# Gated FFN with cross attention: the second normalisation of x split by batch, W0 maxima placed between the steps of the root

**Trace summary.** How to read it: one execution, slowest core, us unless ns; L and a number is a source line. 1 busy time by engine, 2 the same in 40 slices (tenths; PEclk the granted TensorE clock), 3 DMA queues, 4 the chain that set the end, 5 groups by cost and what they waited for, 6 DMA issues and landing times.

```text
span 100.9 us, 1807 instructions
## 1 busy us (share of the span) xinstructions
PE 83.8 (83%) x605; PEld 55.1 (55%) x605; DVE 85.1 (84%) x179; ACT 73.1 (72%) x119; POOL 71.9 (71%) x77
## 2 busy tenths in 40 slices
PE   0019989999999954389999989999989999999950
PEld 0014543443666523276876665767567867778730
DVE  0599999999988999999999999999939999990221
ACT  5008989999969768139999699699699497744520
POOL 6145309999999477269999999999999999500000
PEclk9999999999999997555799999999999999999999
DMA  2999999910000000000000000000000000005023
GB/s 54 365 372 320 367 378 386 405 60 6 0 0 0 0 0 0 6 0 0 0 3 0 3 0 6 0 0 0 0 0 10 0 0 0 0 6 208 0 104 104
DMA packets 4857, 7.99 MB, mean 79 GB/s; under 512 B 366, under 2 KB 2415, under 8 KB 4848
## 3 DMA queue, kind: packets, MB, share of 16 engines
q1 hardware_dynamic: 4848, 7.87, 21.9%
HBM read 6.82 MB, written 1.05 MB: 78 GB/s over the span
## 4 chain that ended last, share of the span: by engine, by line
PE 52%; DVE 29%; ACT 8%; issue 5%; DMA 3%; DVEq 0%; SPq 0%; ACTq 0%
PE fbank L818 10%; PE tbank L795 8%; PE ebank L834 7%; PE abank L834 7%; PE tbank L796 7%; PE abank L818 5%; DVE stats L373 5%; DVE sbank L427 5%; DVE zz L454 4%; DMA xs<-in_x 3%; DVE xs L382 3%; ACT cq L601 2%; PE fbank L809 2%; DVE cs L454 2%; ACT big L640 2%
## 5 line engine op out<-in xcount | busy, mean ns | idle before, releaser
L317 POOL TENSOR_SCALAR_AFFINE_SELECT diag<-amf 128x1024 bf16<-128x1024 f32 (+1 forms) x25 | 26.7, 1073 | 7.4 <-DVE amf L436 7.4
L327 POOL TENSOR_TENSOR tt<-zz,big 128x512 f16<-128x512 f32 (+1 forms) x23 | 25.7, 1133 | 6.9 <-ACT big L640 6.8
L795 PE MATMUL tbank<-diag,tt 128*128 128x128 bf16 x166 | 23.4, 231 | 5.8 <-DVE tt L464 3.1
L795 PEld LDWEIGHTS tbank<-diag,tt 128*128 128x128 f16 x166 | 16.8, 103 | 12.6 <-issue 6.3
L796 PE MATMUL tbank<-diag,big 128*128 128x128 bf16 x166 | 23.3, 230 | 0.0
L640 ACT ACTIVATE big<-zz 128x1024 f16<-128x1024 f32 (+1 forms) x15 | 14.8, 990 | 10.3 <-DVE zz L454 10.3
L427 DVE TENSOR_REDUCE sbank<-w0s 128x8 f32<-128x1024 bf16 (+1 forms) x15 | 17.0, 1141 | 5.2 <-DMA w0s<-in_L_ffn_W 3.5
L796 PEld LDWEIGHTS tbank<-diag,big 128*128 128x128 f16 x166 | 17.2, 104 | 0.6 <-issue 0.3
L327 POOL TENSOR_TENSOR tt<-cs,big 128x512 f16<-128x512 f32 (+1 forms) x13 | 14.8, 1155 | 0.0
L640 ACT ACTIVATE big<-cs 128x1024 f16<-128x1024 f32 (+1 forms) x10 | 10.0, 1000 | 2.3 <-DVE cs L454 2.3
L818 PE MATMUL fbank<-w0t,xt 128*128 128x512 f32 x32 | 10.9, 477 | 0.0
(11 more groups left out here) (106 smaller groups left out, 154.9 us busy)
## 6 DMA issues: line engine op xcount, KB each, us to landing
cs<-in_ctx SPq DMA_DIRECT2D x4, 512.0 KB, 5.9
w0s<-in_L_ffn_W SPq DMA_DIRECT2D x7, 256.0 KB, 7.7
w1s<-in_L_ffn_W SPq DMA_DIRECT2D x4, 448.0 KB, 8.9
xs<-in_x SPq DMA_DIRECT2D x2, 512.0 KB, 4.2
out<-xs SPq DMA_DIRECT2D x3, 256.0 KB, 2.4
out<-xs SPq DMA_DIRECT2D x2, 128.0 KB, 1.8
prow<-in_L_xattn_x_scale SPq DMA_DIRECT2D x2, 0.0 KB
prow<-in_L_xattn_x_zp SPq DMA_DIRECT2D x2, 0.0 KB
```

The costliest lines, as they stand in the source:

```text
L317: pool.affine_select(out=diag[:, g % BUFS, 0:n, :], in_=src, compare_op=ALU.is_equal, fill=0.0, base=0, pattern=[[0, n], [-1, P]], channel ...
L327: pool.tensor_tensor(tt[:, g % BUFS, cols], ZZ[g % len(ZZ)][:, cols], big[:, g % BUFS, cols], ALU.subtract).then_inc(t_pool, 1)
L795: pe.matmul(dst, tt[:, q, cols], diag[:, q, c0 + c, :], start=True, stop=False)
```

**Old kernel.**

| what | value |
|---|---|
| median of 3 runs | 102.9 us (102.71 to 102.99) |
| profiled execution, its time | 102.66 us |
| its span in the trace | 100.9 us |
| TensorE busy | 83.8 us (83%) |
| VectorE busy | 85.1 us (84%) |
| ScalarE busy | 73.1 us (72%) |
| GpSimd busy | 71.9 us (71%) |
| mean granted TensorE clock | 0.947 of full speed |

**Computes.**

```python
x = x + tanh(g_xattn) * (fake_quant(layernorm(x)) @ fake_quant(ctx))
X = layernorm(x).astype(bf16)
Xd, W0d, W1d = (quant_dequant_fp8(v) for v in (X, W0, W1))   # scale = max|128 chunk| / 448
D = gelu(Xd @ W0d.T + bias0).astype(bf16)
E = quant_dequant_fp8(D) @ W1d.T + bias1
x = x + tanh(g_ffn) * E.astype(bf16)
```

**Change tried.** The second layer norm is done in two halves. After attention is added to the tiles of batch 0, their root is taken alone, then x of batch 0 is normalised and quantised; the same follows for batch 1 with a second root. The four-column-wide root steps become two-column-wide, twice. Between the first four steps of each root stand the maxima of one W0 group, two chunks at a time. The order of the groups becomes W0 0 to 3, x of batch 0 (group 4), W0 4 (group 5), x of batch 1 (group 6), W0 5 and 6, and the rest as it was. Jobs 0 to 3 stand behind group 4, jobs 4 and 5 behind group 6, and one job behind each of the groups 7 to 16; the tiles 2 and 3 take their first two column blocks before any tile takes the later ones. The fills behind groups 4, 5 and 6 are four each; that of five behind group 4 goes. ScalarE's order follows, with the gelus of jobs 0 to 3 around the `large` of group 5.

```diff
--- before.py
+++ after.py
@@ -46,7 +46,7 @@
     xg = [("x", k, 0, 2 * HC) for k in range(TT // 2)]
     w1 = [("w1", h, c, n) for h in range(HC) for c, n in parts]
     dg = [("d", i, c, n) for i in range(TT) for c, n in parts]
-    groups = w0[:5] + xg + w0[5:] + w1 + dg
+    groups = w0[:4] + xg[:1] + w0[4:5] + xg[1:] + w0[5:] + w1 + dg
     units = []
     for kind, k, c0, n in groups:
         if kind in ("w0", "x"):
@@ -79,11 +79,11 @@
 
     COLS = [(c, min(UNIT, IC - c)) for c in range(0, IC, UNIT)]
     JOBS = [(i, c, w) for c, w in COLS[:2] for i in (0, 1)]
-    JOBS += [(i, c, w) for c, w in COLS[2:] for i in (0, 1)]
-    JOBS += [(i, c, w) for c, w in COLS for i in (2, 3)]
+    JOBS += [(i, c, w) for c, w in COLS[:2] for i in (2, 3)]
+    JOBS += [(i, c, w) for r in (0, 2) for c, w in COLS[2:] for i in (r, r + 1)]
     unit_at = {u[0:2] if u[0] in ("w0", "x") else u: first_unit[g] + j for g in range(G) for j, u in enumerate(units[g])}
-    slots = list(range(XG[0] + 1, D0 + 1))
-    jobs_at = {g: [n for n in range(len(JOBS)) if n * len(slots) // len(JOBS) == g - slots[0]] for g in slots}
+    jobs_at = {XG[0]: [0, 1, 2, 3], XG[1]: [4, 5]}
+    jobs_at.update({XG[1] + 1 + n: [6 + n] for n in range(len(JOBS) - 6)})
 
 
     LAST = G - 3
@@ -94,7 +94,8 @@
 
     FILL_FIRST = 8
     FILL_ATT = 4
-    FILL = {1: 6, 2: 10, 3: 6, 4: 5}
+    FILL = {1: 6, 2: 10, 3: 6}
+    FILL_X = 4
     BIAS_AT = XG[0] - 1
     SECOND_AT = {D0 + 2 * i + 4: i for i in range(TT) if D0 + 2 * i + 4 <= G}
     MORE_BANKS = first_unit[D0 + 2]
@@ -348,9 +349,7 @@
             diagonals(3)
             subtract(1)
             subtract(2)
-            diagonals(4)
             subtract(3)
-            subtract(4)
             for g in range(XG[0], G):
                 diagonals(g)
                 subtract(g)
@@ -412,9 +411,10 @@
 
             at_amax = {}
 
-            def amax(g):
+            def amax(g, b0=0, b1=None):
 
                 kind, k, c0, n = groups[g]
+                b1 = b1 or n
                 if kind == "w0":
                     dve.wait_ge(w0_in[k], 16)
                 elif kind == "x":
@@ -424,7 +424,8 @@
                 else:
                     done = [m for m, (i, c, w) in enumerate(JOBS) if i == k and c < c0 + n][-1] + 1
                     dve.wait_ge(d_ready, done)
-                at_amax[g] = mark(dve.tensor_reduce(am[:, g % AMS, 0:n], source(g).rearrange("p (c e) -> p c e", e=P),
+                at_amax[g] = mark(dve.tensor_reduce(am[:, g % AMS, b0:b1],
+                                                    source(g)[:, b0 * P:b1 * P].rearrange("p (c e) -> p c e", e=P),
                                                     AX.X, ALU.max, apply_absolute_value=True))
 
             def floor_amax(g):
@@ -543,40 +544,56 @@
             add_attention(1)
             for i in (0, 1):
                 dve.wait_ge(x1_ready, i + 1)
-                spread(i)
-            amax(4)
-            floor_amax(4)
-            invert(4)
-            divide(4)
+                last = spread(i)
+            dve.wait_ge(dve_step, last)
+            for i in (0, 1):
+                root_at[0] = gather(i)
+
+            between = XG[0] + 1
+            for n in range(ROOT_STEPS):
+                root_step(slice(0, TB), n)
+                if n < QW // 2:
+                    amax(between, 2 * n, 2 * n + 2)
+            minus_mean(slice(0, TB))
             add_attention(2)
             add_attention(3)
+
+
+            amax(XG[0])
+            floor_amax(XG[0])
+            floor_amax(between)
+            invert(XG[0])
+            invert(between)
+            divide(XG[0])
             for i in (2, 3):
                 dve.wait_ge(x1_ready, i + 1)
                 last = spread(i)
             dve.wait_ge(dve_step, last)
-            for i in range(TT):
+            for i in (2, 3):
                 root_at[0] = gather(i)
+            subtract(XG[0])
+            between = XG[1] + 1
             for n in range(ROOT_STEPS):
-                root_step(slice(0, TT), n)
-            minus_mean(slice(0, TT))
-            amax(XG[1] + 1)
-
-
-            amax(XG[0])
-            floor_amax(XG[0])
-            invert(XG[0])
-            divide(XG[0])
+                root_step(slice(TB, TT), n)
+                if n < QW // 2:
+                    amax(between, 2 * n, 2 * n + 2)
+            minus_mean(slice(TB, TT))
+            divide(XG[0] + 1)
             amax(XG[1])
             floor_amax(XG[1])
+            floor_amax(between)
             invert(XG[1])
-            floor_amax(XG[1] + 1)
+            invert(between)
             divide(XG[1])
-            invert(XG[1] + 1)
-            subtract(XG[0])
             amax(XG[1] + 2)
+            divide(XG[1] + 1)
             floor_amax(XG[1] + 2)
-
-            for g in range(XG[1], G):
+            subtract(XG[1])
+            amax(XG[1] + 3)
+            invert(XG[1] + 2)
+            floor_amax(XG[1] + 3)
+
+            for g in range(XG[1] + 1, G):
                 if g + 3 < G:
                     amax(g + 3)
                 if g + 2 < G:
@@ -625,7 +642,7 @@
 
             def normalise(i):
 
-                act.wait_ge(norm_ready, 1)
+                act.wait_ge(norm_ready, i // TB + 1)
                 act.activation(xb[:, i, :], xs[:, i, :], ACT.Identity, scale=rstd[:, i:i + 1],
                                bias=nmr[:, i:i + 1]).then_inc(xb_ready, 1)
 
@@ -690,27 +707,33 @@
             move_q1(3)
             large(1)
             sum_rows(1)
+            large(2)
             move(0)
-            large(2)
+            normalise(0)
+            normalise(1)
             large(3)
             move(1)
+            move(2)
             large(4)
-            move(2)
-            normalise(0)
-            normalise(1)
             move(3)
+            move(4)
             normalise(2)
             normalise(3)
+            gelu(0)
+            gelu(1)
             large(5)
-            move(4)
+            gelu(2)
+            gelu(3)
             large(6)
             move(5)
-            for g in range(XG[1], G + 1):
+            large(7)
+            move(6)
+            for g in range(XG[1] + 1, G + 1):
                 if g >= MOVE_FIRST:
                     move(g - 1)
                 if g + 1 < G:
                     large(g + 1)
-                if XG[1] < g < MOVE_FIRST:
+                if XG[1] + 1 < g < MOVE_FIRST:
                     move(g - 1)
                 for n in jobs_at.get(g - 1, ()):
                     gelu(n)
@@ -866,6 +889,8 @@
                 if g == BIAS_AT:
                     for n in range(4):
                         bias(n)
+                if XG[0] <= g <= XG[1]:
+                    fill(FILL_X, ebank[:, :], cl[:, 0, 0, :])
                 for n in jobs_at.get(g, ()):
                     first(n)
                 if g > D0:
```

**Predicted.** VectorE was taken to bound up to about 44 us, then no single engine, with GpSimd and VectorE full. Lateness +1.6 us less TensorE's 0.6 gave about +1.0, taken as +0.9: 103.8 us, range 102.2 to 105.3.

**Outcome.** The edit cost 2.7% of the run time.

| what | before | changed |
|---|---|---|
| median | 102.94 us (102.71 to 103.28, 4 runs) | 107.09 us (104.97 to 109.09, 4 runs) |
| ratio | | 1.027, 95% interval 1.0206 to 1.0333 |
| profiled execution, its time | 102.66 us | 106.37 us |
| its span | 100.9 us | 104.7 us |
| mean granted TensorE clock | 0.947 | 0.979 |

The change costs 2.7%, three times what was forecast, though the mean clock is higher.

What follows compares the result with a forecast made beforehand.

Steps and rivals of the forecast that it cites:

- The direction and the bounding engines: Whole kernel: slower 0.60, same 0.14, faster 0.26; VectorE bounds up to about 44 us, behind that no single engine.
- The second root: VectorE, 28.07 to 30.38 us: a second root costs 2.3 us, interleaved maxima hide 0.5 us, leaving 1.8 us.
- the two gelus: ScalarE puts two gelus before the `large` of group 5; named as a cost, without a size of their own.
- VectorE's and GpSimd's lateness carries through: GpSimd's group 7 about 1 to 1.5 us later; VectorE's 1.8 us reaches GpSimd by group 9, about +1.6 us onward.
- The rival: Tail: GpSimd and VectorE bind less, TensorE keeps some 2 of its 5 us saved, about 100.9 us; faster had 0.26.
- TensorE takes back 0.6 us: At group 18 TensorE, relieved of jobs, regains the 0.6 us by which it trailed GpSimd.
- The clock: The half-speed stretch of TensorE's clock shrinks; listed as a gain, without a size of its own.
- the first term of the sum: GpSimd from group 9 on: about +1.6 us later, since it can't catch up.

**Why the prediction was wrong.**

The change made the kernel 2.7% slower (ratio 1.027, 1.0206 to 1.0333); forecast was +0.9 us, and the profiled span grew by 3.8 us. The direction and the bounding engines were right, the size was not.

**Main cause.** The largest steady part, 1.5 of some 2.8 us, is not the second root but a delay that the new order makes, by fills that stand ahead of it. ScalarE normalises x of batch 1 behind the move of x of batch 0, and TensorE turned x of batch 0 only at 35.16 us, 1.9 us after its data was ready at 33.30: ten fills behind an earlier W0 group had pushed the turn of the W0 group ahead of it from 30.55 to 31.91 us, and six fills and four bias matmuls followed. So the normalisation started at 36.78 us instead of 35.3. VectorE stood idle for 1.92 us for it, and GpSimd, which needed a result that ScalarE makes behind it, for 6.25 us; after that GpSimd had no gap. With three fills in place of the ten VectorE's wait fell to 0.46 us and GpSimd reached the W0 group that follows x (group 7) 1.5 us earlier. With fills in the late idle time in both (some more of them in the second), the kernel with ten early fills took 105.38 us (ratio 1.0238) and the one with three 103.48 us (ratio 1.0097; on another chip, each ratio is to the kernel before on the same chip). Shortening the second root by 1.2 us, on the other hand, left GpSimd's time from an earlier W0 group to group 7 at 18.20 us (18.21 with the root whole). In the kernel before the same ten fills started 1.14 us earlier and far ahead of x: TensorE idled for 1.26 us before it turned the first x group at 37.32 us, so they held up nothing there.

**The second root.** It was put at 2.3 us, less 0.5 us that the interleaved maxima would hide. Mis-sized: over the same work VectorE's busy time grew by 1.05 us only. About as much remains: with three early fills and with fills in the late idle time, the changed kernel took 103.48 us against 102.53 (ratio 1.0097, 1.0082 to 1.0112). That this is the root's is shown only in part: five steps instead of eleven in the first root brought that kernel to 102.84 us, 0.64 us of the 1.2 us taken away, the rest going into a wait for the attention of batch 1. A rival that no run tests is the two gelus that the forecast named and gave no price of their own: in the changed kernel ScalarE did them from 38.20 to 39.56 us ahead of the step for the W0 group that GpSimd was waiting for, though that group's data had been ready since 36.41 us.

**VectorE's and GpSimd's lateness carries through.** Right in part, and the step that the forecast rested on. GpSimd was to start group 7 1 to 1.5 us late and be 1.6 us late from group 9 on; it was 2.7 us late in both places. That it has no gap in which to catch up was right. That its lateness is VectorE's, handed on, was not: GpSimd was released by ScalarE at 40.59 us and worked without a gap from there, and ScalarE's step for group 7 was ready 1.37 us before GpSimd came to it. In the kernel before, where GpSimd does wait for that step, the handing on was tested: with only its root split in two, 2.1 us more of VectorE, it was 1.9 us slower (104.72 against 102.80 us). The rival, that TensorE's saved work would start the tail earlier, falls: TensorE was busy 17.8 instead of 19.4 of 20 us from 50 to 70 us, and waited instead.

**TensorE takes back 0.6 us.** Right: GpSimd's 2.73 us at group 7 arrived as 2.18 us at the first product with W1, which now starts 0.70 us after GpSimd ends group 18, the last one ahead of it, and started 1.66 us after it before.

**The clock.** The forecast counted the half-speed stretch at 39 to 49 us as shrinking, and it went altogether, for no gain, as TensorE was not what the others waited for. It overlooked that the same relief of TensorE opens gaps later. From 75 to 82 us of the changed kernel, busy us by engine with the granted clock behind them:

```profile
core 0: us, PE busy (x) PEld busy (x) DVE busy (x) ACT busy (x) POOL busy (x), PEclk, DMA share, GB/s
75.00:77.50 2.50, 1.27 (x17) 0.91 (x16) 2.50 (x5) 2.26 (x6) 2.50 (x4) 1.00 0.00 0
77.50:80.00 2.50, 1.41 (x14) 0.94 (x14) 2.50 (x6) 2.15 (x4) 2.50 (x3) 0.97 0.03 7
80.00:82.00 2.00, 2.00 (x5) 1.62 (x6) 2.00 (x5) 1.02 (x2) 2.00 (x3) 0.50 0.00 0
```

TensorE was busy 1.27 and 1.41 of 2.5 us, then the clock fell from the 2.4 to the 1.2 GHz level just as the products with W1, which bound the end, began: 3.68 instead of 2.11 us for the first eight, +1.57 us. The Trainium skill, page "TensorE: Matmul & The Clock Gate", Part 1, says that the throttled clock is the default state and that activity releases it, and that the point where it switches varies from run to run. On the second point this case agrees: the kernel with the short second root had mean clocks of 0.980 to 1.000 over four runs. Fills in the late gaps held the clock at 1.000 in three of four runs and gave 105.31 instead of 106.37 us in the profiled executions; the intervals of the ratios (1.0238, 1.0200 to 1.0276, against 1.027) overlap, so over the runs that the ratio counts this part is smaller than the 1.57 us of the one trace (2.8 us less the 1.5 and 1.0 us of the other two parts leaves about 0.3, an estimate), and its mean size stays open.

The sum that holds for the profiled execution: 1.5 us (order and early fills) plus the 1.2 us that are left (VectorE's work, small waits and perhaps the gelus, not told apart) at group 7, less 0.55 us taken back by TensorE, plus 1.57 us of half clock, 3.7 us of 3.8.

The step that failed is thus the first term of the sum, +1.6 us from group 9 on, which measured 2.72 us. Lateness ahead of the x groups was counted as VectorE's work alone, and the forecast did not follow batch 1's normalisation to what stands ahead of it on ScalarE and, through that, on TensorE: that path cost 1.5 us. The sum also had no term for a clock that falls in the tail, 1.57 us in the profiled execution.

**What to carry to other kernels.**

When work moves forward in fixed instruction streams, follow each moved instruction to the ones now ahead of it on its engine, and those to what they wait for: a filler that nobody waited behind becomes cost once something that others wait for is pulled in behind it. In this kernel relief for an engine that was not the bound bought nothing, and on TensorE it cost in some runs: gaps of about half the time just ahead of the stretch where it does bound were followed by half clock there. Place fills by the new idle time whenever the order changes.

**What the runs showed of the hardware.**

- The granted clock fell after TensorE idle times that were all short: in the kernel with three early fills, gaps of 0.23, 1.01 and 0.50 us between 58 and 64 us were followed by half clock from 64 to 74 us; in the changed kernel gaps of 0.22, 1.01 and 0.48 us between 59 and 65 us were not, and the longest before its fall at 80 us was 1.36 us.
- The fall is not fixed by the program. The kernel with the short second root had the same gaps of TensorE as the changed one (1.01, 0.23, 0.29, 1.36 and 0.43 us) and kept its clock: its first product with W1 took 2.11 us.
- A reduction over two chunks (128 x 256) started every 0.39 us with a small dependent root step in each interval, so that eight chunks and four root steps took 1.6 us (22.61 to 24.2 us), where one reduction over eight chunks took 1.14 us from its start to that of the next instruction, and four steps alone 0.78 us: 0.3 us were hidden in each root.
